# Sorting edges of a graph kernel: products alternate between two PSUM banks across chunks, the next chunk's attributes are turned earlier, and a load is issued after the second bias

## What was changed

Across chunks the products now go to bank 4 + (j + m) % 2, where m counts the five products of chunk j, so that the last product of a chunk and the first of the next lie in different banks. The turning of the next chunk's attributes, and ScalarE's copy of them, move from the head of the next chunk to ahead of this chunk's second `edge_down` step and behind its third bias. ScalarE issues the load of the 64 attributes after its second bias instead of ahead of it. The first chunk's turning stands ahead of the loop, and the last turn is written out.

```diff
--- before.py
+++ after.py
@@ -918,7 +918,7 @@
 
             def keep_edges(t, j, m):
                 act.wait_ge(e_down, (t * JB + j) * KEEPS + m + 1)
-                got = bank(4 + m % 2)[0:EP, :]
+                got = bank(4 + (j + m) % 2)[0:EP, :]
                 if m < 4:
                     to = stage[0:EP, j, 4 * (m % 2):4 * (m % 2) + 4, D + (m // 2) * P:D + (m // 2 + 1) * P]
                     act.copy(to, got.rearrange("p (a f) -> p a f", a=4)).then_inc(e_kept, 1)
@@ -936,32 +936,40 @@
             def load_stage(t, j):
                 act.dma_start(stage[0:EP, j, :, 0:D], a64_v[:, bass.ds(j * IB + t * CS, CS), :]).then_inc(stage_loaded[j], 16)
 
-            def fill(t, j):
+            def keep_attr(t, j):
                 i = t * JB + j
                 act.wait_ge(attr_turned, i + 1)
                 if past(i, 2):
                     act.wait_ge(e_up, i * 3 - 3)
                 act.copy(attT[:, j % 2, :], bank(7)[:, 0:2 * EP]).then_inc(attr_kept, 1)
+
+            def fill(t, j, last_one=False):
+                i = t * JB + j
                 bias(t, j, 0)
                 if past(i, 1):
                     keep_edges(*chunk(t, j, -1), 4)
                     stage_ids(*chunk(t, j, -1))
+                bias(t, j, 1)
                 if past(i, JB):
                     act.wait_ge(rows_sent[j], t * (16 * CS))
                     hold(act)
                 load_stage(t, j)
-                bias(t, j, 1)
                 keep_edges(t, j, 0)
                 keep_edges(t, j, 1)
                 bias(t, j, 2)
+                if not last_one:
+                    keep_attr(*chunk(t, j, 1))
                 keep_edges(t, j, 2)
                 keep_edges(t, j, 3)
 
+            keep_attr(0, 0)
             for j in range(JB):
                 fill(0, j)
-            with act.Fori(1, QT) as t:
+            with act.Fori(1, QT - 1) as t:
                 for j in range(JB):
                     fill(t, j)
+            for j in range(JB):
+                fill(QT - 1, j, j == JB - 1)
             keep_edges(QT - 1, JB - 1, 4)
             stage_ids(QT - 1, JB - 1)
             barrier(act, "sorted")
@@ -1219,10 +1227,10 @@
                 for h in range(2 if p < 2 else 1):
                     m = 2 * p + h
                     if past(i, 1) or m >= 2:
-                        pe.wait_ge(e_kept, i * KEEPS + (0, -1, 1, 2, 3)[m])
-                    to = bank(4 + h)[0:EP, :]
+                        pe.wait_ge(e_kept, i * KEEPS + (m - 1))
+                    to = bank(4 + (j + m) % 2)[0:EP, :]
                     for _ in range(12 if m == j == 0 else 1):
-                        pe.matmul(bank(4 + h), zerob[:, :], each(iota1b[:, 0:P], 4), start=True, stop=True)
+                        pe.matmul(bank(4 + (j + m) % 2), zerob[:, :], each(iota1b[:, 0:P], 4), start=True, stop=True)
                     pe.matmul(to, onesb[:, 0:EP], be2p[:, p, :], start=True, stop=False, skip_group_check=True)
                     if h == 0:
                         pe.wait_ge(e_act, i * 3 + p + 1)
@@ -1232,8 +1240,7 @@
                                          start=False, stop=True, skip_group_check=True)
                     last.then_inc(e_down, 1)
 
-            def sort_step(t, j):
-                turn_attr(t, j)
+            def sort_step(t, j, last_one=False):
                 look_up(t, j)
                 i = t * JB + j
                 pe.wait_ge(attr_kept, i + 1)
@@ -1243,13 +1250,18 @@
                 edge_up(t, j, 1)
                 edge_down(t, j, 0)
                 edge_up(t, j, 2)
+                if not last_one:
+                    turn_attr(*chunk(t, j, 1))
                 edge_down(t, j, 1)
 
+            turn_attr(0, 0)
             for j in range(JB):
                 sort_step(0, j)
-            with pe.Fori(1, QT) as t:
+            with pe.Fori(1, QT - 1) as t:
                 for j in range(JB):
                     sort_step(t, j)
+            for j in range(JB):
+                sort_step(QT - 1, j, j == JB - 1)
             edge_down(QT - 1, JB - 1, 2)
             pe.wait_ge(acc_ready, 1)
             for k, (src, at) in enumerate(((acc3[1], 0), (acc3[2], 3), (acc3[0], 0), (acc4, 3))):
```

## The computation

```python
for l in range(5):
    h = leaky(x @ W1[l] + b1[l]) @ W2[l] + b2[l]
    e = leaky(edge_attr_32 @ We1[l] + be1[l]) @ We2[l] + be2[l]      # made in the sort stage, for all l
    agg = segment_sum(h[src] * e * dot_scale[l], dst)
    x = layer_norm(x + agg * res_w[l]) * ln_g[l] + ln_b[l]
...
agg = segment_sum(relu(x[src] + edge_attr_64), dst)                 # last block: its rows are staged there too
```

## Baseline

| | |
|---|---|
| median of 3 runs | 7263.68 us (7249.06 to 7277.8) |
| the profiled execution: its time, its span | 7279.41 us, 7277.8 us |
| TensorE, VectorE, ScalarE, GpSimd busy | 77%, 72%, 40%, 43% of the span |
| mean granted TensorE clock | 0.877 |
| `edge_down` products (L1231), first and last start | 125.3 and 1554.7 us |

### Its profile

The page is one execution under the profiler, slowest core; times in us unless marked ns, Lnnn a source line. Parts: engine busy times, 40 slices in busy tenths (PEclk is TensorE's granted clock), DMA queues, the critical chain, the costliest instruction groups (busy, mean ns, idle before and its releaser), DMA issues. The chain is left out here.

```text
span 7277.8 us, 277545 instructions
## 1 busy us (share of the span) xinstructions
PE 5581.7 (77%) x87504; PEld 4594.4 (63%) x87511; DVE 5235.6 (72%) x14769; ACT 2933.9 (40%) x5054; POOL 3154.9 (43%) x4856
## 2 busy tenths in 40 slices
PE   4888888855555467777777777776889998999777
PEld 3666666633444357677677677676857776777676
DVE  7555555568999968888788788788955554555698
ACT  2444444423444534334344343343833332333343
POOL 1777767648777535445355354453000000000254
PEclk9989889975555579999899899898969998999999
DMA  2666666632222368778688587685631111111497
GB/s 73 195 190 189 187 179 191 184 104 63 73 72 74 125 195 230 191 192 230 154 229 231 154 229 208 173 230 159 244 114 61 62 64 47 64 64 64 113 237 202
DMA packets 1403295, 1098.83 MB, mean 151 GB/s; under 512 B 1012405, under 2 KB 1171820, under 8 KB 1393466
## 3 DMA queue, kind: packets, MB, share of 16 engines
q1 hardware_dynamic: 787494, 772.05, 34.5%
q0 software_dynamic: 224768, 240.90, 13.7%
q10 hardware_dynamic: 390804, 82.65, 6.2%
HBM read 815.28 MB, written 278.78 MB: 150 GB/s over the span
## 5 line engine op out<-in xcount | busy, mean ns | idle before, releaser
L542 POOL DMA_DIRECT2D big<-rows x2592 | 1421.8, 549 | 3245.3 <-issue 2301.5
L1316 PE MATMUL ps<-big 128*128 128x64 bf16 x41472 | 1922.4, 194 | 619.4 <-DVE big L1818 223.7
L1316 PEld LDWEIGHTS ps<-big 128*128 128x128 fp8e4 x41472 | 1688.1, 98 | 698.5 <-issue 686.1
L1328 PE MATMUL ps<-big 128*128 128x64 bf16 x20736 | 1734.1, 194 | 11.2 <-issue 5.8
L811 POOL DMA_INDIRECT rows<-big x800 | 1038.1, 1298 | 529.0 <-issue 356.9
L1328 PEld LDWEIGHTS ps<-big 128*128 128x128 bf16 x20736 | 1069.9, 98 | 21.7 <-issue 13.8
L1607 DVE SCALAR_TENSOR_TENSOR big<-big 128x1000 f32<-128x1000 f32 (+1 forms) x300 | 359.6, 1199 | 664.2 <-ACT big L917 438.0
L1037 ACT CAST big<-big 128x512 bf16<-128x512 f32 x720 | 445.4, 619 | 902.2 <-DVE big L1831 901.4
L1276 PE MATMUL ps<-identb,big 128*128 128x128 bf16 x2304 | 441.8, 294 | 395.4 <-DVE big L1719 300.3
L1231 PEld LDWEIGHTS ps<-big 128*125 128x125 f32 (+1 forms) x4800 | 678.1, 210 | 101.1 <-issue 57.9
L1043 ACT CAST big<-big 128x512 bf16<-128x512 f32 x864 | 534.0, 618 | 455.8 <-issue 336.3
(11 more groups left out here) (264 smaller groups left out, 9442.8 us busy)
## 6 DMA issues: line engine op xcount, KB each, us to landing
big<-ohsD SPq DMA_DIRECT2D x432, 512.0 KB, 3.8
big<-ohdD SPq DMA_DIRECT2D x432, 320.0 KB, 4.3
big<-rows POOLq DMA_DIRECT2D x2592, 32.0 KB, 3.8
big<-rows SPq DMA_DIRECT2D x2592, 32.0 KB, 3.6
big<-maskD SPq DMA_DIRECT2D x50, 1600.0 KB, 6.7
big<-rows ACTq DMA_DIRECT2D x1728, 32.0 KB, 3.6
big<-keyT SPq DMA_DIRECT2D x100, 488.3 KB
maskD<-big SPq DMA_DIRECT2D x25, 1600.0 KB, 6.2
```

Of the source, the lines that this page charges most:

```text
L542: eng.dma_start(edge[:, s.r, j, :], rows[bass.ds(v[s.r * (hi - lo) + j - lo], P), col]).then_inc(landed[s.r], 16)
L1316: last = pe.matmul(pG[g.r][:, j * D:(j + 1) * D], ohsR[:, g.r, at:at + P].bitcast(F8), slices[:, g.r, q, (3 * k + c) * D:(3 * k + c + 1) * D],
L1328: last = pe.matmul(pacc[:, bass.ds(w[j], D)], hot[:, g.r, j * P:(j + 1) * P], parts[:, g.r, c, j * D:(j + 1) * D], start=False, stop=False ...
```

## A guess before measuring

The loop of TensorE's product, ScalarE's copy or bias and VectorE's activation was the bound. Savings of 0.8 + 0.6 + about 0.4 made 1.8 us a chunk; 1.2 taken, 120 us over 100 chunks: 7144 us, 8 in 10 within 7065 to 7245.

## Timing with the edit

The edit hardly moved the run time (-0.45%).

The kernel after the change took 7234.74 us (median of 8 runs, 7210.12 to 7245.71) beside 7266.47 us before it on the same chip: a ratio of 0.9955, with a 95% interval of 0.994 to 0.997. It is faster by 32 us where 120 us were predicted: the time lies inside the stated range, near its upper end, and the change of 0.45% just inside the band "within 0.5%".

What follows compares the result with a forecast made beforehand.

Steps and rivals of the forecast that it cites:

- the band "within 0.5%": Whole kernel: the case that its time stays within 0.5% of the time before, given a chance of 0.17.
- what sets the pace: Sort stage, 14.5 us a chunk: the loop of TensorE's product, ScalarE's copy or bias and VectorE's activation limits, GpSimd close behind.
- The 0.8 us for the bank: Sort stage: alternating banks remove the first product's wait for the previous chunk's last copy, 44.8 us in 55 chunks.
- the 0.6 us for the attributes: Sort stage: early turning lets the next chunk's first product start without the attributes' copy, 33.8 us in 800 us.
- The 0.4 us of clock: Sort stage, TensorE: fewer long gaps give clock back, about 0.4 us a chunk, estimated from eight slow products.
- The load's new place: Sort stage: ScalarE's second bias no longer waits behind its load (1.56 us); GpSimd's load waits, 35.3 us, do not shrink.
- the strongest counter-case: Sort stage already at GpSimd's and the transfers' pace; later load starves scatters 0.4 us a chunk more: 7304 us; no separate chance.
- The 14.5 us a chunk: Sort stage before the change: 55 chunks counted in 800 us from ScalarE's 165 biases, 100 chunks in all.
- The cap: Sort stage: GpSimd's scatters with their gaps take 12.6 us a chunk, which limits the gain to 1.9 us a chunk.
- The clock of the later stages: Behind the sort stage: the change was said to act only in the sort stage, so no term was given here.

## Review

### Why the prediction was right in direction and wrong in size

**The main cause of the measured outcome** is that the sort stage is held back by the load of the 64 edge attributes, which the change neither shortens nor splits. In a second trace of the kernel before, GpSimd's 800 scatters waited 138.5 us for these loads and, apart from a gap of 0.3 us behind each scatter, for nothing else; a load landed a median of 17.3 us after its issue began and up to 27.5 us; and ScalarE was held at 31 of the 100 issues, by 229 us in all. With the load cut into one of 112 and one of 13 partitions, and nothing else changed, the kernel before took 0.986 of its time and ended the sort 99 us earlier. With the same cut, the kernels before and after the change ended the sort within 3 us of each other (1510.4 and 1507.7 us). With the load cut ScalarE waited for landed scatters instead: 112 us in the kernel before and 249 us in the kernel after, where the kernel before with the load whole had 0 us of this wait. The change itself took 42 to 44 us off the sort by the traces, and 32 us (ratio 0.9955) and 58 us (0.9924, another chip) off the whole time by the medians. That this is what can be fitted around the holds is a reading of the traces, not a separate result.

**The step that failed: what sets the pace.** The prediction took the loop of TensorE's product, ScalarE's copy and VectorE's activation as the limit, with GpSimd's 12.6 us a chunk as a cap close behind. The loop did get shorter: where no issue was held, the two common distances of one load's issue to the next fell from 10.9 and 13.1 us to 10.3 and 12.6 us. But the time that ScalarE was held rose from 229 to 262 and 281 us, and TensorE's wait only moved: from 164.7 us behind the bias that followed the held load to 182.1 us behind the copies that follow it now (140 to 1440 us). The kernel with the alternating banks alone took 1.0017 of the time before, with the early turning alone 0.9985, with both 0.9946 and, on another chip, 0.9950. The forecast added up waits of 0.8 + 0.6 + 0.4 us a chunk and kept 1.2 us of them; the stage gave 0.4 us.

**The terms of that sum.** The 0.8 us for the bank counts one gap twice: it adds the idle time of the weight loads (30.1 us in 800 us) to that of the products (14.7 us), but the two stand idle together: each of the 13 waits in those 14.7 us ended with one of the weight loads. In one chunk of that trace the product waited 1.34 us until 1003.46 us, and its weight load waited in the same gap:

```profile
1003.45 0.10 PEld L1225 LDWEIGHTS ps<-iota1b,zerob 128*128 128x128 bf16 x1 [1.73 <-issue]
```

Counted once the term is at most 0.55 us a chunk. Of the 0.6 us for the attributes (33.8 us) the trace put 18.0 us, 0.3 us a chunk, behind their copy. The 0.4 us of clock did not come: from 600 to 1400 us the granted clock was 0.89 and, in a second trace, 0.92 before the change, and 0.91 after it.

**The load's new place** was priced as no help, and in the strongest counter-case as a loss, 0.4 us a chunk of starved scatters. With it alone the kernel took 0.9960 of the time before, and the sort 28 us less; added to the other two parts it took 14 to 21 us off the sort, and made no difference in time that is clear of noise. GpSimd's waits for the load fell from 138.5 to 103.5 us, where the prediction said that they do not shrink. The reading that fits is that a bias of 1.1 us, on which TensorE's next step hangs, now runs ahead of the hold instead of behind it; the 29 holds of that run, at 1.1 us each, would make 32 us. The size agrees, but no run isolates it.

**The trace that the sum was read from** showed an execution whose sort ended 46 us later than in the second one (1656.3 and 1609.8 us; 31 of the 46 us lie ahead of the end of the last scatter). In it only 2 issues of the load took over 1 us, while ScalarE was late by itself after events that the profile calls remote, and half of its chunks took between 12.9 and 14.6 us. Part of the waits on which the sum rests were of that execution alone: in the second trace of the same kernel the products with zeros that open a bank waited 2.6 us in 800 us, not 41.4, and the bias waited for no unnamed event; the wait for the attributes was there, 24.6 us. The first trace also lacks records: 2152 landings where the second has 3200, for the scatters of one of the four buffers, so what it names as releasers is less certain. Why that execution was so, stays open. The timings side with the second trace: against it, moving the load, the whole change and the cut load took 28, 42 to 44 and 99 us off the sort, and the medians on one chip fell by 27, 32 and 58, and 112 us; against the first trace the sorts would have gained 74, 88 to 91 and 146 us. The 14.5 us a chunk were not typical: from the first scatter to the last, the second trace took 14.0 us a chunk, and the kernel after 13.6.

**The cap** of 12.6 us a chunk was too low. With the load out of the way GpSimd ran without waits at 13.1 us, as its scatters took 1.34 us each when they came densely and 1.29 us with the waits between. From the 14.0 us a chunk of the second trace to 13.1 us there are 0.9 us, less than the 1.2 us that were forecast: measured against that trace, no shortening of the loop could have given them while the scatters kept this pace.

**The clock of the later stages** was right to be left out, but it hides the gain in a single pair of traces. In the first pair the sort ended 91 us earlier and the time fell by 42 us, mostly since the stage that turns the counts took 431 us at a clock of 0.69 after 392 us at 0.79. Over eleven traces, unchanged in that code, this stage took 392 to 439 us at 0.79 to 0.68; the kernel before itself had 392 and then 414 us, the kernel after 431 and then 412 us. So most of that loss is the spread of one execution to the next. A smaller cost of the change is not excluded: the six traces with the early turning average 423 us in this stage and the five without it 413 us. The Trainium skill, TensorE: Matmul & The Clock Gate, Part 1, says of the warm-up that the point at which the clock rises varies from run to run of one kernel. The traces agree in that the clock differs between executions of the same code; here it is the mean clock of a whole stage that does. That the first trace of before had the fastest such stage of all and the slowest sort is why its total looked usual.

**Why cutting the load helps.** The uncut load of 125 partitions leaves 150 semaphore landings in 25 loads, six each; cut into 112 and 13 partitions each load leaves 30 (750 recorded in full). The Trainium skill, DMA: Bandwidth & Descriptors, "Why a DMA increments its semaphore by 16 and not by 1", says that a transfer issued by an engine such as ScalarE uses the largest number of DMA engines up to 16 that divides its outer dimension, that each of them adds one when its data has landed, and that the issuing sequencer adds the rest of the 16 at once. By that rule 125 partitions go over 5 engines (5 + 1 landings), 112 over 16 and 13 over 13 (16 + 13 + 1), and the landings counted agree; where an issue was not held, the first of the six stood a median of 0.45 us after the issue began. All 31 issues that took over 1 us in the second trace of the kernel before began while one or two earlier loads of ScalarE had not landed; the 43 that began with none in flight all took under 1 us, and so did 26 that began with one. That these few engines are full, with the other loads of 125 partitions as well, is an inference: the traces give the busy share of the 16 engines together (about 0.70 in the kernel after, 200 us stretches), not of each. No run cut the load in two and left it on few engines, so it is not excluded that the smaller size of each transfer is what helps.

### What to carry to other kernels

Before adding up the waits that a change removes, ask which engine is held at an issue: one long row in an engine's queue of transfer issues, and a wait that moves from one instruction to the next behind it, point to the real limit. If the last engine of the pipeline waits for a transfer in flight, shortening the loop of the others buys little; cutting that transfer so that it spreads bought 1.4% here where three reorderings bought half a per cent. And trace the kernel before twice when the sum rests on one stage, since here two executions of the same code differed by 46 us in it.

### What the runs showed of the hardware

- A load of 250 KB into 125 partitions, issued by ScalarE, landed a median of 17.3 us and up to 27.5 us after its issue began (kernel before, second trace), and 31 of 100 such issues held ScalarE, for up to 13.2 us. All 31 began with an earlier load of ScalarE in flight; none of the 43 that began with none was held. What an issue is held by beyond that is not shown. Cut into 112 and 13 partitions, the load of the kernel after had a longest issue of 3.3 us, and GpSimd waited 1.5 us in all for it. In the kernel before, cut the same way, the 25 loads with all landings on record took a median of 11.3 us and at most 15.2 us.
- The granted clock of one and the same stage, behind identical code, came out between 0.68 and 0.79 over eleven traces, and the stage took 392 to 439 us with it, a spread of 47 us, more than the change under study gained.
